# The first FFN product in float32 as well, and a new order of the tail before the block scores

## The diff under test

The hidden units are now one float32 matmul per block, from `h2t` and `w1` as they are. The copies and subtractions that made the parts are gone from ScalarE (16 copies of `w1`, 2 of `h2t`), VectorE (6 and 2) and GpSimd (10), and so are their buffers. On TensorE the last contexts are transposed ahead of the first projection; the sums of SB come in one piece behind the last projection; the sum of GB moves from ahead of the rank products to between hidden pieces 1 and 2. ScalarE takes the square root ahead of the copy of the row of CB, copies the row of GB after the rank products, and reads the gate GB out of PSUM, which VectorE did before.

```diff
...
-        place = ExitStack()
-        kt = sb("kt", [P, PAIRS, S], F16, place)
-        qt1 = sb("qt1", [P, PAIRS, ROWS], F16, place)
-        qt2 = sb("qt2", [P, PAIRS, 2, ROWS], F16, place)
-        place.close()
-        w1_hi_later = sb("w1_hi_later", [P, KB, INTER - BANK], F32R)
-        h2_hi = sb("h2_hi", [P, KB, ROWS], F32R)
-        h2_lo = sb("h2_lo", [P, KB, ROWS], F32R)
-        sb("rest_of_qt", [P, (MB - 8) * ROWS])
+        kt = sb("kt", [P, PAIRS, S], F16)
+        qt1 = sb("qt1", [P, PAIRS, ROWS], F16)
+        qt2 = sb("qt2", [P, PAIRS, 2, ROWS], F16)
         second_gate_sign = sb("second_gate_sign", [P, E])
...
-        place = ExitStack()
-        w1 = sb("w1", [P, KB, INTER], F32, place)
-        place.close()
-        w1_lo = sb("w1_lo", [P, KB, INTER], F32R)
+        w1 = sb("w1", [P, KB, INTER])
         w2 = sb("w2", [P, MB, E])
...
-
-        DVE_W1 = [(0, 0), (0, 1), (0, 2), (1, 0), (1, 2), (2, 0)]
-        POOL_W1 = [(n, k) for n in range(NP) for k in range(KB) if (n, k) not in DVE_W1]
...
-            for n, k in POOL_W1:
-                at, cols = PIECES[n]
-                pool.wait_ge(s_w1h, KB * n + k + 1)
-                pool.tensor_tensor(w1_lo[:, k, at:at + cols], w1[:, k, at:at + cols], w1_hi(n, k).bitcast(F32),
-                                   ALU.subtract).then_inc(s_w1l_pool, 1)
-
...
-            def w1_high(i):
-
-
-                n, k = divmod(i, KB)
-                at, cols = PIECES[n]
-                act.wait_ge(s_w1[n], 16)
-                act.activation(w1_hi(n, k), w1[:, k, at:at + cols], ACT.Copy).then_inc(s_w1h, 1)
-
...
                     c2_high(g - 1)
-                if g >= QUADS - KB:
-                    w1_high(g - (QUADS - KB))
...
-            w1_high(4)
-            w1_high(5)
-
             act.activation(moments[:, 1, 2:3], moments[:, 1, 1:2], ACT.Sqrt)
-            for i in range(6, 13):
-                w1_high(i)
-            copy_mod_row(STEPS[CB])
             act.wait_ge(s_var, 2)
             act.activation(moments[:, 0, 2:3], moments[:, 0, 1:2], ACT.Sqrt, bias=eps_sb[:, :]).then_inc(s_std, 1)
-            copy_mod_row(STEPS[GB])
-            for i in range(13, KB * NP):
-                w1_high(i)
+            copy_mod_row(STEPS[CB])
             act.wait_ge(s_ln2, 1)
...
             last.then_inc(s_h2[0], 1)
-            for half in range(2):
-                ks = slice(half * KB // 2, (half + 1) * KB // 2)
-                act.wait_ge(s_h2[half], 1)
-                act.activation(h2_hi[:, ks, :], h2t[:, ks, :], ACT.Copy).then_inc(s_h2h, 1)
             act.wait_ge(s_r, 1)
             act.activation(r_parts[:, :], ps[:, BANK_R, 0:ROWS], ACT.Copy).then_inc(s_rh, 1)
+            copy_mod_row(STEPS[GB])
+            act.wait_ge(s_modsum, DONE[GB])
+            act.activation(gate_bc[:, 1, :], ps[:, BANKS_MOD[STEPS[GB]], :], ACT.Copy).then_inc(s_gate2, 1)
             for n in range(NP):
...
                     last = dve.tensor_scalar(modcol[:, CA, t:t + 1], src[:, 1:2], 1.0, None, ALU.add)
-                elif LATER[t - KB] == GB:
-                    last = dve.tensor_copy(gate_bc[:, 1, :], src)
                 else:
...
-            def w1_low(i):
-                n, k = DVE_W1[i]
-                at, cols = PIECES[n]
-                dve.wait_ge(s_w1h, KB * n + k + 1)
-                dve.tensor_tensor(w1_lo[:, k, at:at + cols], w1[:, k, at:at + cols], w1_hi(n, k).bitcast(F32),
-                                  ALU.subtract).then_inc(s_w1l_dve, 1)
-
...
-            w1_low(0)
             normalize_contexts(0)
-            w1_low(1)
-            w1_low(2)
             copy_context_columns(0)
...
             copy_last_contexts()
-            w1_low(3)
             copy_context_columns(1)
...
             copy_context_columns(2)
-            w1_low(4)
...
             read_mod(STEPS[CB])
-            w1_low(5)
             dve.wait_ge(s_ln2, 2)
...
             last.then_inc(s_h2[1], 1)
-            for half in range(2):
-                ks = slice(half * KB // 2, (half + 1) * KB // 2)
-                dve.wait_ge(s_h2h, half + 1)
-                dve.tensor_tensor(h2_lo[:, ks, :], h2t[:, ks, :], h2_hi[:, ks, :].bitcast(F32), ALU.subtract).then_inc(s_h2l, 1)
-
...
-            read_mod(STEPS[GB])
...
             g = gate_bc[:, 1, :]
+            dve.wait_ge(s_gate2, 1)
             chain[0] += 1
...
-            mod_sums(STEPS[SB], range(0, 1))
+            transpose_contexts(2)
             project(0)
-            transpose_contexts(2)
             transpose_context_rows(2)
             project(1)
-            mod_sums(STEPS[SB], range(1, 2))
             transpose_context_rows(3)
...
             project(3)
+            mod_sums(STEPS[SB])
             mod_rows(STEPS[CB])
             mod_rows(STEPS[GB])
-            mod_sums(STEPS[SB], range(2, KB))
             mod_sums(STEPS[CB])
...
                 mm.then_inc(s_ln2, 1)
-            mod_sums(STEPS[GB])
-
...
                 at, cols = PIECES[n]
-                if n == 2:
-                    pe.wait_ge(s_modout, DONE[GB])
+                if n == 3:
+                    pe.wait_ge(s_gate2, 1)
                 for k in ks:
                     if n == 0:
-                        pe.wait_ge(s_h2l, 1 + k // (KB // 2))
-                    if (n, k) in DVE_W1:
-                        pe.wait_ge(s_w1l_dve, DVE_W1.index((n, k)) + 1)
-                    else:
-                        pe.wait_ge(s_w1l_pool, POOL_W1.index((n, k)) + 1)
-                    mm = three_passes(pe, ps[:, BANKS_H[n], 0:cols], [(h2_hi[:, i, :], h2_lo[:, i, :]) for i in range(KB)],
-                                      [(w1_hi(n, i), w1_lo[:, i, at:at + cols]) for i in range(KB)], [k])
+                        pe.wait_ge(s_h2[k // (KB // 2)], 1)
+                    pe.wait_ge(s_w1[n], 16)
+                    mm = pe.matmul(ps[:, BANKS_H[n], 0:cols], h2t[:, k, :], w1[:, k, at:at + cols], start=k == 0, stop=k == KB - 1,
+                                   skip_group_check=True)
                 if ks[-1] == KB - 1:
...
             units(1)
+            mod_sums(STEPS[GB])
             units(2, range(0, 3))
```

More of the change, by code:

```diff
@@ L143, in adaln_block @@
         sb("rest_of_wm2", [P, 256])
-        w1_hi_first = sb("w1_hi_first", [P, KB, BANK], F32R)
         first = ExitStack()
@@ L251, in adaln_block @@
         s_gate = sem("gates_ready")
+        s_gate2 = sem("second_gate_read_out")
         s_xb = sem("own_x_with_bias")
@@ L315, in adaln_block @@
         s_out = sem("output_stored")
-        def w1_hi(n, k):
-            at, cols = PIECES[n]
-            return w1_hi_first[:, k, :] if n == 0 else w1_hi_later[:, k, at - BANK:at - BANK + cols]
         def weighed_sum(t):
```

## What the kernel has to compute

```python
mod = (_silu(L0_c) @ L0_wmod).reshape(L0_c.shape[0], 6, 1, -1)
sa, ca, ga, sb, cb, gb = (mod[:, 0], mod[:, 1], mod[:, 2], mod[:, 3], mod[:, 4], mod[:, 5])
ga = (2 * (ga >= 0) - 1) * jnp.maximum(jnp.abs(ga), 0.25)      # gb likewise
h = _layernorm(x, axis=-1) * (1 + ca) + sa
x = x + ga * attention(h)                                      # causal, rotary, softmax, out_w
h = _layernorm(x, axis=-1) * (1 + cb) + sb
# ffn(h): per row and per block of 32 hidden units only the unit with the
# largest score of the rank-16 product counts
inter = h @ c1_w.T @ c2_w.T
idx = jnp.argmax(inter.reshape(rows, INTER // 32, 32), axis=-1) + jnp.arange(0, INTER, 32)
out = sum_k relu(w1[idx_k] . h) * w2t[idx_k]
x = x + gb * out
```

## The kernel as it stood

| what | value |
|---|---|
| median time | 131.94 us |
| profiled execution, its time | 131.16 us |
| profiled execution, span of the slowest core (5) | 129.4 us |
| spans of the eight cores | 126.0 to 129.4 us |
| TensorE, matmul busy | 116.3 us, 90% of the span |
| VectorE, ScalarE, GpSimd busy | 88.4, 69.0, 70.8 us |
| granted TensorE clock of core 5, 97 to 99 us, 99 to 101 us, 101 to 103 us | 0.70, 0.50, 0.95 |
| the same clock, in each stretch from 60 to 97 us and from 103 to 118 us | 1.00 |
| chain that ended last, by engine | PE 81%, DMA 6%, DVE 6%, SPq 3%, issue 2%, ACT 1% |

### One profiled run, no edit

One profiled execution on the slowest core, in us unless ns is written; L12 is line 12 of the kernel. 1 busy time (PEld: TensorE's weight loads), 2 busy tenths in 40 slices (PEclk: granted clock), 3 DMA queues, 4 the chain that ended last, 5 costly groups with the idle time before them and its releaser, 6 DMA issues.

```text
span 129.4 us, 2363 instructions; the slowest of 8 cores (126.0 to 129.4 us)
## 1 busy us (share of the span) xinstructions
PE 116.3 (90%) x887; PEld 82.3 (64%) x887; DVE 88.4 (68%) x203; ACT 69.0 (53%) x120; POOL 70.8 (55%) x58
## 2 busy tenths in 40 slices
PE   0693989999999999999999999996987999999990
PEld 0681945684778876555445555784743788988880
DVE  3549836499856822678689999786789599991022
ACT  5201152598096797869679878897774100302000
POOL 8994403359499899133659999966895000000000
PEclk9999555999999999999999999999996899999998
DMA  1989999999991000000059999999999100000011
GB/s 23 191 268 318 302 329 316 209 282 315 274 218 21 0 5 0 3 0 0 0 159 291 300 255 296 329 300 306 338 284 360 51 0 0 0 5 0 0 41 41
DMA packets 12871, 20.78 MB, mean 161 GB/s; under 512 B 1414, under 2 KB 4486, under 8 KB 12860
## 3 DMA queue, kind: packets, MB, share of 16 engines
q1 hardware_dynamic: 12860, 20.64, 54.3%
HBM read 20.37 MB, written 0.26 MB: 159 GB/s over the span
## 4 chain that ended last, share of the span: by engine, by line
PE 81%; DMA 6%; DVE 6%; SPq 3%; issue 2%; ACT 1%
PE ps L330 11%; PE ps L1466 9%; PE ps L332 9%; PE ps L331 9%; PE ps L1225 7%; DMA wm<-in_wmod 6%; PE ps L1258 4%; PE ps L1288 4%; PE ps L1055 3%; PE ps L1133 3%; PE ps L1164 3%; PE ps L1115 3%; PE ps L1321 3%; PE ps L1074 2%; PE ps L1078 2%
## 5 line engine op out<-in xcount | busy, mean ns | idle before, releaser
L867 DVE CUSTOM_DVE_ANT_0 masked<-ps,masks_sb 128x512 bf16<-128x512 f32 x32 | 20.9, 685 | 3.2 <-PE ps L1225 3.1
L431 POOL TENSOR_TENSOR wq_lo<-wq_raw,wq_hi 128x512 fp32r<-128x512 f32 x10 | 14.5, 1461 | 12.2 <-ACT wq_hi L528 12.2
L330 PE MATMUL ps<-wq_hi,h_lo 128*128 128x512 f32 x36 | 16.5, 458 | 0.0
L332 PE MATMUL ps<-wq_hi,h_hi 128*128 128x512 f32 x36 | 14.4, 401 | 0.0
L331 PE MATMUL ps<-wq_lo,h_hi 128*128 128x512 f32 x36 | 14.3, 398 | 0.0
L1466 PE MATMUL ps<-w,hid_t 128*128 128x256 f32 x56 | 12.4, 379 | 0.0
L635 ACT ACTIVATE probs<-ps 128x512 f32<-128x512 f32 (+1 forms) x16 | 11.1, 704 | 2.3 <-PE ps L1264 2.2
L1466 PEld LDWEIGHTS ps<-w,hid_t 128*128 128x128 f32 x56 | 10.5, 190 | 1.3
L497 POOL TENSOR_TENSOR w_lo<-w,w_hi_later 128x512 fp32r<-128x512 f32 (+1 forms) x9 | 9.6, 1096 | 3.0 <-ACT w_hi_later L649 3.0
L1225 PE MATMUL ps<-kt,qt 64*128 64x512 f16 x32 | 11.2, 386 | 0.0
L446 POOL TENSOR_TENSOR wm<-wm 128x512 f32<-128x512 f32 x5 | 6.7, 1337 | 7.0 <-ACT wm L523 6.7
(11 more groups left out here) (160 smaller groups left out, 270.2 us busy)
## 6 DMA issues: line engine op xcount, KB each, us to landing
wm<-in_wmod SPq DMA_DIRECT2D x4, 1024.0 KB, 15.1
w<-in_w1t SPq DMA_DIRECT2D x3, 1024.0 KB, 14.2
w<-in_w2t SPq DMA_DIRECT2D x3, 1024.0 KB, 17.1
wm<-in_wmod SPq DMA_DIRECT2D x4, 512.0 KB, 9.3
wq_raw<-in_qkv_w SPq DMA_DIRECT2D x2, 1024.0 KB, 12.4
xk<-in_x_keys SPq DMA_DIRECT2D x4, 256.0 KB, 5.7
wq_raw<-in_qkv_w SPq DMA_DIRECT2D x4, 256.0 KB, 9.5
ow<-in_out_w SPq DMA_DIRECT2D x1, 1024.0 KB, 10.1
```

The lines of the kernel that those rows point to most:

```text
L330: eng.matmul(out_ap, l_lo, r_hi, start=k == 0, stop=False, skip_group_check=True)
L332: mm = eng.matmul(out_ap, l_hi, r_hi, start=False, stop=k == len(lhs) - 1, skip_group_check=True)
L431: pool.tensor_tensor(wq_lo[:, n, k, :], wq_raw[:, n, k, :], wq_hi[:, n, k, :].bitcast(F32), ALU.subtract).then_inc(s_wql_pool, 1)
L867: dve.tensor_tensor_reduce(masked[:, w % 3, :], ps[:, BANKS_A[w], :], mask_q, 1.0, LOWEST, ALU.add, ALU.max, row_max[:, w:w + 1]).then_inc ...
```

## Timing with the edit

Slower: a run takes 1.8% more time than it did.

The changed kernel took 133.31 us (median of four runs, 132.51 to 135.55), the kernel before 131.69 us in the same comparison: ratio 1.018, 95% interval 1.012 to 1.024. In a later comparison of the same two kernels the recorded ratio was 1.029 (1.020 to 1.037), with medians of 133.01 and 130.73 us, whose ratio is 1.017. It is slower, and the forecast of 130.5 us with a range up to 132.0 is missed on the wrong side. Ratios leave out runs in which one die was disturbed (where too few are left, none is given), and medians are of all runs.

A forecast was written before the change was run, and what follows sets the result against it. Bound: TensorE without a gap from the rank products to the end; ahead of it projection, VectorE's norm and modulation. Tail growth 3.3 less 4.7 saved gives -1.4 us: 131.9 becomes 130.5 us, range 128.8 to 132.0.

The forecast's parts named there:

- The tail grows by 3.3 us: TensorE from the block scores on: twelve wide float32 blocks add 2.1 us, four narrow 0.3, the moved sum of GB 0.86.
- VectorE's norm gives 2.0 us once GpSimd is still: Norm ahead of the rank products: without GpSimd's subtractions, VectorE's slowed operations and their neighbours give back 2.0 us.
- The first projection gives 1.3 us: Projection: no 0.73 us wait for VectorE, last contexts transposed before it, an earlier last exponential; 1.3 us saved.
- Without the sum of GB the rank products start 0.8 us sooner: Ahead of the rank products: with the sum of GB moved behind the block scores, they start 0.8 us sooner.
- Part of the stretch at clock 0.50 goes, 0.6 us: Ahead of the block scores: part of the stretch at half clock should go, saving 0.6 us.
- the gain ahead: Everything saved ahead of the block scores, from projection, norm, earlier rank products and less low clock: together 4.7 us.
- The rival that was named: TensorE idles during the norm, so first float32 blocks, rank products and scores run at half speed: 133.0 us; no own chance.
- the 0.05 for slower by over 2%: Whole kernel: chance 0.05 of slower by over 2%, beside 0.74 for within 2% and 0.21 for faster by over 2%.

## Afterwards

### Why the prediction was wrong

The main cause, outright: moving the sum of GB from ahead of the rank products into the stretch behind the block scores. With that one move undone the kernel took 130.92 us beside 130.80 before, ratio 1.001 (0.995 to 1.006), where the change as a whole had 1.018 (1.012 to 1.024). The move costs twice. The sum is 0.86 us of TensorE where TensorE has no gap, and the wait for the modulated rows that it used to fill, 0.87 us, is left empty; behind that the granted clock fell to 0.50 on seven of eight cores in one profile of the changed kernel and on three of eight in another, and where it fell, rank products to block scores took 4.45 us and not 2.90. With the sum put back it fell there on none of eight, and that stretch took 2.90 us on all of them.

- *The tail grows by 3.3 us: 2.4 for the float32 blocks, 0.86 for the sum of GB.* Right. It grew by 3.07 us on every core, from 23.89 to 26.96; the block that runs ahead of the scores is the rest. With the sum put back it was 26.10, so the float32 product is 2.21 us of it and the sum 0.86.
- *VectorE's norm gives 2.0 us once GpSimd is still.* Right: 5.03 us became 3.12 (-1.91). SBUF — State Buffer (Terms), in the Trainium skill, says that VectorE and GpSimd arbitrate for one pair of ports and that the loser blocks for a whole instruction; the trace agrees in kind, with 0.73 us for a one-column operation beside GpSimd's subtraction and 0.22 without it. The norm thereby left the chain, and TensorE's own rows and sums took its place.
- *The first projection gives 1.3 us, since it no longer waits for VectorE and the contexts are transposed ahead of it.* Wrong, both halves. The transpose ahead brings its own wait for the copy of the contexts, 0.55 us, and then its own work, so the block starts 0.83 us behind the contexts where it was about 1.0. And behind it TensorE waited for instructions, 0.05 to 1.49 us by core; before, that wait was up to 0.53 us, on four cores. With the product alone and the old order the first block started 0.17 us behind the contexts, and the gap behind it was 0.51 to 2.13 us; with the new order alone the block started 1.5 us behind them, and the gap was at most 0.13 us: who comes earlier waits longer. The stage went from 5.51 to 5.95 us instead of down by 1.3; on three cores the clock fell in it as well, and it took 7.8 to 8.0 us.
- *Without the sum of GB the rank products start 0.8 us sooner.* They started 0.30 us sooner behind the normalized rows. The chain had passed from VectorE to TensorE's own rows and sums, 3.6 us from the projection to the transposes, and the modulation by ScalarE behind them is the same as before. The sum had stood in a wait: at full clock it takes 0.86 us, and the wait that it left is 0.87. Only what the low clock had added to it came back.
- *Part of the stretch at clock 0.50 goes, 0.6 us.* This step was the worst. I read the low clock as a cost that shrinks with the work, and took its work out; it had lain over the sum, where the wait for the rows hid much of it, and over the rank products, and came to lie over the rank products, the first unit block and the block scores: +1.19 us instead of -0.6.

So the gain ahead was priced at 4.7 us and came to 0.6 (1.91 + 0.30 less 0.44 and 1.19), against 3.07 us of growth: +2.5 us where -1.4 was forecast. The rival that was named, TensorE idle during the norm and a clock that falls as before over the first float32 blocks, rank products and scores, had the effect right and its cause only in part: the norm had left the chain, with TensorE busy from the projection to the transposes, and the idle stretch was the one that the sum of GB had filled. Its 133.0 us is near the 133.31 measured, and that the number came out so near is partly luck; it is 0.8% above 131.9 and so had a place neither in the 0.05 for slower by over 2% nor in the range, which ended at 132.0.

What the two parts are worth, each alone: the float32 product with the old order 0.996 (0.991 to 1.002), no difference; the new order with the old product a median of 132.20 us beside 130.80, with no interval, so its effect is not shown.

Open: why the clock falls behind the same 0.87 us on some cores and executions and not on others; what the low clock in the projection, on three cores of the changed kernel's first profile and on none of its second, added to the time; why the kernel with six more warm-up matmuls took 129.85 us once and 132.4 to 134.1 in its other four runs; what makes the wait for instructions 0.05 us in one core and 1.5 in the next; whether the projection would be shorter if the boundary stood in a stretch that waits anyway, which was not tried.

### What to carry to other kernels

Work that stands in a wait can be free, and it may also be what keeps the clock up: before moving it out of the wait, price its full time in the new place and the low clock over what then follows the hole. An engine that other engines delay may be bounded by a second thing that hides behind the first; look in the chain for "issue" gaps of a few tenths near the place, on all cores; the kernel before showed up to 0.53 us of it on four of eight. Removing GpSimd's work paid as read, 1.9 us, because the slowed VectorE operations were on the chain and the undisturbed duration stood in the same trace.

### What the runs showed of the hardware

TensorE waited for its own instructions for up to 0.53 us in the kernel before, 1.5 us in the changed one and 2.1 with the product alone, at a fixed number in its stream: 24 instructions more ahead of it (six small matmuls) moved the gap, on all eight cores, from behind the first projection block into the last contexts. It was met while the DMA engines were 95 to 100% busy with weights, and the queue "instruction" had one transfer of 0.02 MB in the us before (85 to 86 us on core 7, gap from 87.14 to 88.36). Runtime: NRT & Kernel Launch (Instruction fetch mechanics), in the Trainium skill, says that instructions are refilled in blocks of 16 KiB and that crossing a boundary is mostly hidden; the size agrees with the 0.02 MB seen. The crossing was hidden on four of eight cores of the kernel before and on five of eight in the second profile of the changed one, and cost up to 1.5 us on the others.

With 0.87 us empty ahead of the rank products the granted clock was 0.50 (1.2 GHz) afterwards on seven of eight cores, on three of eight in a second execution, and on one of eight in an execution with six more warm-up matmuls at the start. With the same stretch filled, by the sum of GB in the new order or in the old one or by matmuls of no use, it was 1.00 (2.4 GHz) on eight of eight, in each of three profiles. So a hole of 0.87 us can be followed by the low clock and need not be.

The six more warm-up matmuls cut TensorE's wait behind them from 1.76 to 5.23 us, by core, to 0.26 to 1.87 us, and the clock, which had been at 0.50 for a stretch between 9 and 20 us on all eight cores, stayed at 1.00 there on all eight; the last contexts then ended at 84.1 us and not at 85.3 (medians of the cores). In the seven profiles of kernels with the old number of warm-ups four cores of 56 were without that low stretch.
